# Norms, router and row sending of an expert stage moved into its shared jobs

## What was changed

Only groups 0 and 1 are normed ahead of job 0. Groups 2 to 7 are normed inside jobs 0 to 2, two for each job: `back`, statistics, root and norm in parts 0 and 4, forward transposes and features in parts 2 and 6, in PSUM banks 6 and 7. The logits are made in parts 0 to 3 of job 3, and the choice of experts in its parts 3 to 6. The places are counted in job 4, and the rows are sent in jobs 4 to 6, 22 transfers for each job. The results of all shared jobs but job 5 use banks 4 and 5; the loop over the middle shared jobs is unrolled. The loads of the first weights are no longer issued alternately with the stores of the rows. `statistics`, `totals`, `positions`, `read_logits`, `choose`, `chosen`, `weigh`, `count` and `places` are the old statistics loop, matmuls behind job 0, `choices` and `places`, cut into pieces that do the same work.

```diff
@@ -1763,14 +1763,25 @@
     JS = NG
+    FIRST = 2
+    NORM_JOBS = (NG - FIRST) // 2
+
+    def norm_group(j, m):
+
+        return FIRST + 2 * j + m // 4 if j is not None and j < NORM_JOBS else None
+
+    def rows_bank(g):
+
+        return g * 2 if g < FIRST else 6
+
+    def feature_bank(g):
+
+        return 4 if g < FIRST else 6
+
     def jobs(eng, body):
         body(0, 0, None, None)
-        body(1, 1, None, (0, 0, None))
-        with eng.Fori(1, JS // 2 - 1) as i:
-            for b in range(2):
-                body(i * 2 + b, b, None, (i * 2 + (b - 1), 1 - b, None))
-        for g in (JS - 2, JS - 1):
+        for g in range(1, JS):
             body(g, g % 2, None, (g - 1, (g - 1) % 2, None))
         body(JS, None, 0, (JS - 1, (JS - 1) % 2, None))
         with eng.Fori(1, E - 1) as e:
@@ -1793,7 +1804,7 @@
     def y_bank(j, b, e):
-        return 6 if e is None and b == 1 and not is_last_shared(j) else 4
+        return 6 if e is None and j == NORM_JOBS + 2 else 4
     def w1(w, m, kc):
         return w[:, m, kc * P:(kc + 1) * P]
@@ -1819,7 +1830,8 @@
             if q >= 2:
                 sp.wait_ge(w_ready, q - 1)
             sp.dma_start(w_stage[:, q % 2, :], io["we"][q]).then_inc(w_loaded[q % 2], 16)
-            send_rows(q)
+        for g in range(NG):
+            send_rows(g)
         def load_weights(q0, first, last):
@@ -1876,19 +1888,20 @@
             pool.tensor_tensor(w_lo[:, m, :], w_stage[:, m % 2, :], w_hi[:, m, :].bitcast(F32), ALU.subtract).then_inc(w_ready, 1)
-        pool.wait_ge(place_ready, 1)
-        for i in range(2):
-            pool.wait_ge(ht_sent[i], 16 * NG // 2)
         sends = [(k, t) for k in range(2) for t in range(NT)]
-        per = -(-len(sends) // (JS - 2))
+        first = NORM_JOBS + 1
+        per = -(-len(sends) // (JS - 1 - first))
         for j in range(JS):
-            for k, t in sends[j * per:(j + 1) * per]:
+            if j == first:
+                pool.wait_ge(place_ready, 1)
+            for k, t in sends[(j - first) * per:(j - first + 1) * per] if j >= first else []:
                 pool.indirect_dma_start(out=rows_for[:, :], in_=rec[:, t, :], in_offset=None,
                                         out_offset=bass.IndirectOffsetOnAxis(ap=place_u[:, k * NT + t:k * NT + t + 1], axis=0),
                                         bounds_check=E * CAP - 1, oob_is_err=False).then_inc(dispatched, 16)
             if j == JS - 1:
                 for m in range(FC):
                     low_weights(FC + m, m)
+            pool.wait_ge(ht_sent[j % 2], 16 * (j // 2 + 1))
             pool.wait_ge(y_read, j + 1)
             pool.dma_start(acc[j * G:(j + 1) * G, :].rearrange("(t p) d -> p t d", p=P), yo[:, 0:GT, :],
                            accum_op=ALU.add).then_inc(y_sent, 16)
@@ -1927,22 +1940,26 @@
             act.wait_ge(ve_done, g + 1)
             act.activation(std[:, g % 2], var_eps[:, g % 2], ACT.Sqrt).then_inc(std_done, 1)
-        root(0)
-        for g in range(NG):
+        def normalise(g):
             act.wait_ge(nmr_done, g + 1)
             for t in range(GT):
-                ins = act.activation(rec[:, g * GT + t, 0:D], ps[:, (g % 2) * 2 + t // 2, (t % 2) * D:(t % 2 + 1) * D], ACT.Identity,
+                ins = act.activation(rec[:, g * GT + t, 0:D], ps[:, rows_bank(g) + t // 2, (t % 2) * D:(t % 2 + 1) * D], ACT.Identity,
                                      scale=rstd[:, g % 2, t:t + 1], bias=nmr[:, g % 2, t:t + 1])
             ins.then_inc(rec_ready, 1)
-            if g + 1 < NG:
-                root(g + 1)
+
+        def features(g):
             act.wait_ge(fwd_done, g + 1)
             for c in range(DC):
-                ins = act.activation(x32[:, c, g * G:(g + 1) * G], ps[:, 4 + c, :], ACT.Identity,
+                ins = act.activation(x32[:, c, g * G:(g + 1) * G], ps[:, feature_bank(g) + c, :], ACT.Identity,
                                      scale=ln_g[:, c:c + 1], bias=ln_b[:, c:c + 1])
             ins.then_inc(feat_ready, 1)
-        act.wait_ge(gap_ready, 1)
-        act.activation(small[:, 1, :], small[:, 0, :], ACT.Exp).then_inc(gate_exp_done, 1)
+
+        root(0)
+        normalise(0)
+        root(1)
+        features(0)
+        normalise(1)
+        features(1)
         def read_turned(e, q):
             act.wait_ge(turned, e * 3 + (q + 1))
@@ -1997,6 +2014,15 @@
                 act.activation(g_hi[:, m % 2, 0:n], g32[:, 0:n], ACT.Copy).then_inc(g_hi_ready, 1)
                 if m == 0 and last:
                     result(*last)
+                if e is None and j < NORM_JOBS:
+                    if m % 4 == 0:
+                        root(norm_group(j, m))
+                        normalise(norm_group(j, m))
+                    if m % 4 == 2:
+                        features(norm_group(j, m))
+                if e is None and j == NORM_JOBS and m == 6:
+                    act.wait_ge(gap_ready, 1)
+                    act.activation(small[:, 1, :], small[:, 0, :], ACT.Exp).then_inc(gate_exp_done, 1)
                 if has_next(j, e) and m >= 1:
                     high_weights(j, e, m - 1)
                 if has_next(j, e) and 2 <= m < 5:
@@ -2011,17 +2037,27 @@
         pe.wait_ge(consts_ready, 1)
         def back(g):
-            if g >= 2:
-                pe.wait_ge(rec_ready, g - 1)
-                pe.wait_ge(ht_ready, g - 1)
+            if g > FIRST:
+                pe.wait_ge(feat_ready, g)
             for t in range(GT):
                 for c in range(DC):
-                    tr = pe.transpose(ps[:, (g % 2) * 2 + t // 2, (t % 2) * D + c * P:(t % 2) * D + (c + 1) * P],
+                    tr = pe.transpose(ps[:, rows_bank(g) + t // 2, (t % 2) * D + c * P:(t % 2) * D + (c + 1) * P],
                                       x32[:, c, g * G + t * P:g * G + (t + 1) * P], ident[:])
             tr.then_inc(back_done, 1)
+        def forward(g):
+            pe.wait_ge(rec_ready, g + 1)
+            if g >= FIRST:
+                pe.wait_ge(ht_ready, g + 1)
+            elif g:
+                pe.wait_ge(feat_ready, g)
+            for c in range(DC):
+                for t in range(GT):
+                    tr = pe.transpose(ps[:, feature_bank(g) + c, t * P:(t + 1) * P], rec[:, g * GT + t, c * P:(c + 1) * P], ident[:])
+            tr.then_inc(fwd_done, 1)
+
         def logits(g):
-            pe.wait_ge(feat_ready, g + 1)
+            pe.wait_ge(feat_ready, NG)
             pe.wait_ge(small_loaded, 48)
             for t in range(GT):
                 for c in range(DC):
@@ -2030,20 +2066,10 @@
                                    start=(c == 0), stop=(c == DC - 1))
             mm.then_inc(logits_done, 1)
-        back(0)
-        for g in range(NG):
-            if g + 1 < NG:
-                back(g + 1)
-            pe.wait_ge(rec_ready, g + 1)
-            if g >= 1:
-                pe.wait_ge(feat_ready, g)
-            for c in range(DC):
-                for t in range(GT):
-                    tr = pe.transpose(ps[:, 4 + c, t * P:(t + 1) * P], rec[:, g * GT + t, c * P:(c + 1) * P], ident[:])
-            tr.then_inc(fwd_done, 1)
-            if g >= 1:
-                logits(g - 1)
-        logits(NG - 1)
+        for g in range(FIRST):
+            back(g)
+        for g in range(FIRST):
+            forward(g)
         def passes(out, lhs, rhs, start, stop, check=False):
             pe.matmul(out, lhs[0], rhs[0], start=start, stop=False, skip_group_check=check)
@@ -2059,8 +2085,8 @@
                 if not (is_first(j) and m < 2):
                     pe.wait_ge(prod_done, part(j, e, m - 1))
                 elif m == 0:
-                    pe.wait_ge(rec_ready, NG)
-                    pe.wait_ge(ht_ready, NG)
+                    pe.wait_ge(rec_ready, FIRST)
+                    pe.wait_ge(ht_ready, FIRST)
                 halves = [((m % 2) * 2, 0, G)]
             else:
                 pe.wait_ge(w_ready, e * FC + (FC + m + 1))
@@ -2080,11 +2106,9 @@
             pe.wait_ge(g_hi_ready, k + 1)
             if m == 0:
                 if is_first(j):
-                    pe.wait_ge(feat_ready, NG)
-                elif e is None and isinstance(j, int) and j == 1:
+                    pe.wait_ge(feat_ready, FIRST)
+                elif e is None and y_bank(j, b, e) == 6:
                     pe.wait_ge(place_ready, 1)
-                elif e is None and not is_last_shared(j):
-                    pe.wait_ge(y_read, j - 1)
                 elif e is None:
                     pe.wait_ge(y_read, j)
                 else:
@@ -2127,15 +2151,30 @@
                     down(*last, FC - 1)
                 if has_next(j, e) and 2 <= m < 5:
                     turn(0 if e is None else e + 1, m - 2)
-            if is_first(j):
-
-                pe.wait_ge(hot_ready, 1)
-                for x in range(ES):
-                    mm = pe.matmul(ps[0:2 * NT, 7, x:x + 1], hot[:].rearrange("p k t x -> p (k t) x")[:, :, x], ones[:, 0:1], start=True, stop=True)
```

(92 more changed lines are left out.)

## The program it belongs to

```python
h = _layernorm(x, ln_g, ln_b).reshape(Tn, D)        # Tn = 4096, D = 256, applied to a layer-normed x
logits = h @ Wr                                     # 7 experts
top_vals, top_idx = jax.lax.top_k(logits, 2)
gates = jax.nn.softmax(top_vals, axis=-1)
...                                                 # place of each token in its expert, capacity 1.25
xe = jnp.zeros((E_ROUTED, CAPACITY, D), h.dtype).at[idx, pos_c].set(h[tok], mode='drop')
a = jnp.einsum('ecd,edf->ecf', xe, W1)
b = jnp.einsum('ecd,edf->ecf', xe, W3)
ye = jnp.einsum('ecf,efd->ecd', jax.nn.silu(a) * b, W2)
...                                                 # gated, added back to the tokens
shared = jax.nn.silu(h @ W1s) * (h @ W3s) @ W2s
out = routed + shared
```

## Where the time went without the edit

| what | before |
|---|---|
| time, median of 3 | 2989.02 us (2982.32 to 2991.78) |
| profiled execution, time and span | 2993.5 us, 2991.8 us |
| TensorE busy | 2748.5 us, 92% |
| VectorE busy | 1919.9 us, 64% |
| ScalarE busy | 1477.5 us, 49% |
| GpSimd busy | 614.6 us, 21% |
| expert stage: first matmul of the stage | at 2278.12 us |
| expert stage: first matmul of job 0 | at 2340.44 us |

### Its profile

The page is one execution under the profiler, slowest core; times in us unless marked ns, Lnnn a source line. Parts: engine busy times, 40 slices in busy tenths (PEclk is TensorE's granted clock), DMA queues, the critical chain, the costliest instruction groups (busy, mean ns, idle before and its releaser), DMA issues. The chain is left out here.

```text
span 2991.8 us, 54574 instructions
## 1 busy us (share of the span) xinstructions
PE 2748.5 (92%) x21122; PEld 2382.5 (80%) x21122; DVE 1919.9 (64%) x3116; ACT 1477.5 (49%) x2446; POOL 614.6 (21%) x524
## 2 busy tenths in 40 slices
PE   4899999999999999985789987889896999999997
PEld 4788888888888888875678767677786888899997
DVE  3577777777777777774755756955656443445452
ACT  1565556556556655554345454344453333454542
POOL 5011111111111111111100100110102153144543
PEclk8999999999999999996989999999996799999998
DMA  7200000000000000000423222323232121233431
GB/s 162 65 11 11 11 7 11 11 11 11 11 11 7 11 11 11 11 0 18 121 86 99 81 81 91 82 86 114 66 116 74 43 47 35 41 96 93 94 90 26
DMA packets 137935, 154.16 MB, mean 52 GB/s; under 512 B 10871, under 2 KB 113246, under 8 KB 134200
## 3 DMA queue, kind: packets, MB, share of 16 engines
q1 hardware_dynamic: 115232, 128.97, 14.1%
q0 software_dynamic: 16560, 16.89, 4.0%
q10 hardware_dynamic: 5992, 6.12, 0.6%
HBM read 99.52 MB, written 57.70 MB: 53 GB/s over the span
## 5 line engine op out<-in xcount | busy, mean ns | idle before, releaser
L309 ACT ACTIVATE t_h<-t_ps_h,t_b 128x512 f32<-128x512 f32 x384 | 266.0, 693 | 473.2 <-issue 389.9
L584 DVE TENSOR_TENSOR t_h_lo<-t_h,t_h_hi 128x512 fp32r<-128x512 f32 x384 | 265.9, 692 | 137.2 <-ACT t_h_hi L310 136.3
L423 PE MATMUL t_ps_h<-t_a_hi,t_w_hi 128*128 128x512 f32 x768 | 313.8, 409 | 12.8 <-ACT t_h_hi L310 11.1
L424 PE MATMUL t_ps_h<-t_a_hi,t_w_lo 128*128 128x512 f32 x768 | 301.2, 392 | 0.0
L436 PE MATMUL t_ps_y<-t_h_hi,t_w_hi 128*128 128x512 f32 x768 | 300.0, 391 | 0.0
L437 PE MATMUL t_ps_y<-t_h_hi,t_w_lo 128*128 128x512 f32 x768 | 299.2, 390 | 0.0
L310 ACT ACTIVATE t_h_hi<-t_ps_h,t_b 128x512 fp32r<-128x512 f32 x384 | 264.4, 688 | 0.0
L2049 PE MATMUL e_ps<-e_f_hi,e_w_hi 128*128 (+2 forms) x704 | 251.6, 357 | 0.0
L2051 PE MATMUL e_ps<-e_f_hi,e_w_lo 128*128 (+2 forms) x704 | 249.0, 354 | 0.0
L2050 PE MATMUL e_ps<-e_f_lo,e_w_hi 128*128 (+2 forms) x704 | 249.0, 354 | 0.0
L428 PE MATMUL t_ps_h<-t_a_lo,t_w_hi 128*128 128x512 f32 x768 | 237.4, 390 | 0.0
(11 more groups left out here) (291 smaller groups left out, 6694.6 us busy)
## 6 DMA issues: line engine op xcount, KB each, us to landing
e_w_stage<-in_we SPq DMA_DIRECT2D x64, 384.0 KB, 3.1
a_v_by_tile<-a_own_rows SPq DMA_DIRECT2D x40, 512.0 KB, 5.7
a_own_rows<-a_v_two SPq DMA_DIRECT2D x16, 1024.0 KB, 6.8
t_w_stage<-in_wf SPq DMA_DIRECT2D x56, 256.0 KB, 2.6
a_mixed_rows<-a_k_bk SPq DMA_DIRECT2D x12, 1024.0 KB, 4.8
a_v_by_tile<-a_mixed_rows SPq DMA_DIRECT2D x24, 512.0 KB, 7.8
rows_for<-t_fill ACTq DMA_DIRECT2D x5, 910.0 KB
e_xr<-rows_for SPq DMA_DIRECT2D x7, 650.0 KB
```

The costliest lines, as they stand in the source:

```text
L309: act.activation(h32[:, m % 2, :], ps_h[:, m % 2, :], ACT.Relu, bias=b1[:, l, m:m + 1])
L423: pe.matmul(ps_h[:, m % 2, :], w1(w_hi, par, kc, m), a_hi[:, b, kc, :], start=(kc == 0), stop=False)
L424: pe.matmul(ps_h[:, m % 2, :], w1(w_lo, par, kc, m), a_hi[:, b, kc, :], start=False, stop=False)
L584: dve.tensor_tensor(h_lo[:, m, :], h32[:, m % 2, :], h_hi[:, m, :].bitcast(F32), ALU.subtract).then_inc(h_lo_ready, 1)
```

## A guess before measuring

Bound by TensorE, almost always busy at a granted clock of 0.50 before job 0. Terms -46 - 4 + 11 + 14 + 12 = -13 us, less some 3 us for a clock dip, gave 2979 us, range 2966 to 3000.

## Timing with the edit

Run time stayed within half a per cent, up by 0.29%.

The kernel after the change takes 2995.41 us (median of 11 runs, 2991.55 to 3001.77) against 2988.24 us before (11 runs, 2980.04 to 2993.72). The ratio is 1.0029, 95% interval 1.0018 to 1.0040: about 8.7 us slower by the ratio, 7.2 us by the medians. The forecast was 2979 us.

The account below looks back on a forecast made before the run.

Parts of the forecast that it names:

- the sending of rows: From the middle of job 4: 64 issues of 1.28 us, 82 us, ending about as job 7 starts, just early enough.
- The stalls: TensorE waiting for norm, Silu table reload and silu inside the jobs: 2.5 us in five of six groups, 12 us.
- Job 0 started 45.4 us earlier: Ahead of job 0: the change was to start job 0 46 us earlier.
- The transposes: Twelve transposition blocks paid back inside jobs, half of about 1.72 us each at 2.4 GHz: 10 to 11 us.
- The logits: Logits of eight groups, moved into job 3: 14 us paid back at 2.4 GHz.
- the clock forecast: Job 3: the clock dips once, taking some 3 us off the gain.
- The way to slower that I named: Job 3: logits between dense parts drop the clock to 1.2 GHz, four 7.5 us parts take 15, about 3006 us; slower 0.23.
- Counting the places in job 4: Routing tail, some 8 us behind job 0, should cost 4 spread over job 4, so 4 us gained.

## Review

### Why the prediction was wrong

The forecast was 10 us faster; the kernel became 8.7 us slower (ratio 1.0029, 1.0018 to 1.0040). Its 2995.4 us lie inside the range given, 2966 to 3000 us, but on the other side of the time before. **Main cause:** job 0 starts 45.4 us earlier, and 55.2 us are paid back inside the jobs. The largest of the payments that the forecast did not have is in job 7: the sending of rows, moved into jobs 4 to 6, ends too late for the first expert's rows to be there, and job 7 grew from 34.5 to 43.7 us, by about as much as the whole loss. With half of the rows sent, job 7 took 34.5 us again and the ratio was 0.9996 (0.9982 to 1.0010). It is not the only one: with the sends left as they are and the table loads of ScalarE taken out of jobs 0 to 2, jobs 0 to 2 took 12.8 us less and the ratio was 0.9994 (0.9982 to 1.0005). So either of the two losses, taken away alone, brings the kernel back to the time before.

- **The failed step: "The sending of rows takes 64 issues of 1.28 us, 82 us, from the middle of job 4, and ends about as job 7 starts, just early enough."** I had put 0 for a term that measured 9.2 us: TensorE waited 7.0 us for the rows, and the matmuls behind the wait ran at half the clock for some 3 us. Both terms of the step were too small. The sends began 24.8 us into job 4, not in its middle (16.6 us of a plain job), because the matmuls that count the places stand in parts 0 and 1 of the job, and VectorE takes up their result only behind its own part 2, at 2489.5. And they took 90 us, not 82, since some issues last 1.3 to 1.6 us instead of 1.0 and stores of results lie between them. So the last one was over 9.1 us into job 7, not at its start, though job 4 itself had become 6.2 us longer. The landing of the last send (2.1 us) and the load of the rows (8.8 us) were not named in the step, but by themselves they did not make it fail: from the end of the last send to the loaded rows it took 10.4 us, and TensorE was due to turn the rows 12.6 us into job 7, so sends that end as job 7 starts would have been about 2 us early (an estimate from this trace). In the kernel before there was no such tightness: the load of the rows was issued at 2538.7 us and the rows were turned at 2595.9, 57 us later.
- **The stalls were mis-sized.** TensorE waits in the jobs until ScalarE has done a group's norm, loaded the table of silu again and done silu; I expected 12 us of this, 2.5 us in five groups and none in the sixth. Five measured 2.42 to 2.46 us, but the first one, in job 0, 4.57 us: the clock had risen to 1.00 within 3 us of the start of job 0, and in its part 0 TensorE has no `down` of an earlier job (1.4 us) to fill the time; what the rest of the 2.1 us is was not measured. In all 16.8 us.
- **The clock behind the stalls was not in the sum.** After three of the six stalls it was 0.62 to 0.64 over 4 us. With the table loads alone gone the stalls were 1.0 us (3.0 in job 0), the clock was 1.00 in the same places, and jobs 0 to 2 took 12.8 us less: 8.6 from the stalls, and 4.2 outside of them, about what three stretches of 4 us lose at a clock of 0.62 to 0.64. The Trainium skill ("TensorE: Matmul & The Clock Gate", Part 1) says that the default state is throttled and that activity releases the throttle. The 0.62 to 0.64 behind stalls fit that; that the other three stalls, of 2.44 to 2.46 us, left the clock at 1.00 shows that the length of the stall alone does not settle it.
- **What held.** Job 0 started 45.4 us earlier (46 forecast). The transposes cost about 11 us in the jobs (10 to 11 forecast). The logits stretched four parts of 4.14 us to 7.6 to 9.3 us; job 3 grew by 17.6 us (14 and 3 for the clock forecast). The way to slower that I named, a job 3 at half the clock throughout, did not come: its clock was 0.93. Counting the places in job 4 cost 6.2 us, against 8.5 behind job 0 before, so 2 us were gained instead of 4.
- **The missing 20 us add up,** from 10 us faster to a stretch that is 9.9 us longer: 9.2 for the sends, 4.8 for the stalls (nearly all of it the one in job 0), about 4 for the clock behind stalls, 2 for the places.
- **What the norms in the jobs were worth.** With all eight groups normed ahead of job 0 and only the router moved (and the sends with it, into jobs 1 to 6, where they caused no wait), the kernel took 0.9978 (0.9965 to 0.9991) of the time before. In that kernel the part ahead of job 0 is 26.3 us longer than in the changed one, but jobs 0 to 2 of the changed kernel are 33.6 us above three plain jobs of 33.1 us, 16.8 of it stalls. So norming inside the jobs lost some 7 us (an estimate: the difference of the two), and the router's move alone gained 8.5 us of the stretch. In the changed kernel with neither the late sends nor the table loads, which leaves out half of the sends and the roots of six groups, the ratio was 0.9967 (0.9953 to 0.9981).
- **The table loads.** A norm in a job swaps ScalarE's table twice. The first load falls into the wait for the statistics; the second, 1.28 us, stands between the norm and silu, and without the two loads each stall shrank by 1.4 us, that of job 0 by 1.6. The Trainium skill ("ScalarE: Activation LUTs", What ACT_TABLE_LOAD costs) gives about 1283 ns for the load, as the trace shows, and about 1380 ns of drain on top. This trace shows no such drain: the norm ends at 2343.83, the load runs from 2343.85 to 2345.13, silu starts at 2345.14.

What stays open is why the clock fell behind three of the stalls and not behind the others. In the four profiled executions with norms in the jobs it fell behind both stalls of 4.4 to 4.6 us, behind one of the two of 3.0 us, behind four of the ten of 2.4 to 2.5 us, and behind none of the ten of 1.0 us. Job 3 took 50.7 to 53.9 us in these four, with the same code in it; its clock was 0.93 where it took 50.7 us and 0.87 where it took 53.9.

### What to carry to other kernels

Work moved out of a preamble into a stage that TensorE already fills is paid again there. What can be gained is the idle time and the low clock that it leaves behind, so price both sides from rows before calling it hidden. When a producer is moved later, follow its chain to the consumer that needs it, past the last issue to the landing and the load, and compare with the time when the consumer is due: here the chain from the first send to the landed rows took 100 us and was due 7 us earlier. A norm with a root, put between the silus of ScalarE, cost its whole chain with a table load in it each time here, and three of the six stalls cost clock as well.

### What the runs showed of the hardware

- A busy TensorE did not mean a fast one. In the kernel before, transposes alternating with logits of seven columns kept TensorE busy for 22.8 of 23.7 us at a granted clock of 0.50. With the logits moved out of that part, it was busy for only 21.5 of 43.2 us, and the clock was 0.75. Inside job 3, the same logits between dense parts ran mostly at 1.00 (0.93 over the job).
- The 64 indirect sends cost GpSimd 1.4 us each from start to start on average (90 us in all), so a dispatch of this size lasts almost three jobs of 33.1 us.
